# Late chunks of a gate stage in four banks, scan rows turned and loaded at other times, and a last sum moved from VectorE to TensorE and ScalarE

### Which function is being tuned?

```python
xz = in_proj(layernorm(x)); xc, z = split(xz)
xc = silu(depthwise_conv3x3(xc) + conv_b)
xs = [xc by rows, xc by columns, both reversed]            # 4 directions, length L = 16384
x_dbl = einsum('kcd,bkdl->bkcl', x_proj_w, xs)             # per direction: 12 dt rows, 4 B rows, 4 C rows
dts, Bv, Cv = split(x_dbl)
dt = softplus(dt_proj(dts) + bias); A = -exp(A_log)
h_t = exp(dt_t * A) * h_(t-1) + dt_t * B_t * u_t           # 4 states per channel
y_t = sum_n h_t * C_t + D * u_t                            # the four directions are summed
out = x + out_proj(layernorm(y) * silu(z))
```

### What does the change do?

- The x projection gives 84 rows: the four B rows of the column directions that GpSimd uses come a second time, beside the dt rows to be turned. The eight loads that fetched them from DRAM into `turn_in` are gone.
- The last four chunks (29 to 32) of the x projection go to four banks that are free by then and to their own SBUF rows, with no wait for a bank, an evacuation or a store of the two chunks before. ScalarE issues their strips.
- The first loads of the scan (dt rows of six units, B and C rows of four) are issued in the gate stage, and ScalarE's softplus table is loaded at its end.
- The dt turns are at units 1 to 4 (before 2 to 5), the B and C turns at units 12 to 19 (before 6 to 13). Their 12 loads are issued one a unit (before two a unit). In SyncE's order the turn's loads, its stores and the loads of u come after the unit's other loads. Two cuts of u load at unit 21 (before 15), the late u at unit 8.
- In the last pass TensorE adds the y so far into its PSUM sum with an identity matmul, and ScalarE copies the result (before: VectorE added the two).

```diff
@@ gate_and_scan_inputs
+        LATE_XD = CHUNKS - 3
+        late_banks = [xz_ps[0], xz_ps[1], gate_ps, stat_ps]
+        def late_xd(k):
+            i = k.c - LATE_XD
+            return xn[1 - i % 2][0:NXD, i // 2]
+        def store_to_turn(eng, k, rows, stored):
+            lo, hi = 1 if k.is_first else 0, 1 if k.is_last else ROWS
+            strip, first = WW // SEGMENTS, k.s * ROWS - 1
+            for s in range(SEGMENTS):
+                eng.dma_start(scan_ahead.turn_in[TO_TURN * s:TO_TURN * (s + 1), (first + lo) * strip:(first + hi) * strip]
+                              .rearrange("p (h w) -> p h w", w=strip),
+                              rows[NBC:NBC + TO_TURN, lo * WW:hi * WW]
+                              .rearrange("p (h w) -> p h w", w=WW)[:, :, s * strip:(s + 1) * strip]).then_inc(stored, DMA)
...
             def store_xd(k):
+                rows, stored = (late_xd(k), late_stored) if k.c >= LATE_XD else (xd[k.p], xd_stored[k.p])
...
+                if k.c < LATE_XD:
+                    store_to_turn(sp, k, rows, stored)
...
+                if s == CHUNKS + 6:
+                    for p in range(2):
+                        sp.wait_ge(xd_stored[p], XD_DMAS * DMA * ((LATE_XD + 1 - p) // 2))
+                    sp.wait_ge(late_stored, 2 * 2 * DMA)
+                    for x in first_units[3:DTS_DEPTH]:
+                        load_dts(sp, d, scan_ahead, x)
+            sp.wait_ge(late_stored, 4 * 2 * DMA)
+            for x in (first_units[1], first_units[0], first_units[2]):
+                load_dts(sp, d, scan_ahead, x)
...
+            for x in first_units[0:BCS_DEPTH]:
+                load_bcs(sp, d, scan_ahead, x)
+            sp.wait_ge(late_turned, 4 * SEGMENTS * DMA)
...
             def take_xd(k):
                 act.wait_ge(xd_ready, k.c + 1)
-                act.wait_ge(xd_stored[k.p], k.c_pairs * XD_DMAS * DMA)
+                if k.c < LATE_XD:
+                    act.wait_ge(xd_stored[k.p], k.c_pairs * XD_DMAS * DMA)
...
+                        if LATE_XD <= k.back(9).c <= CHUNKS:
+                            turn_late(k.back(9))
...
-            for s in range(CHUNKS + LATE):
+            for s in range(CHUNKS + LATE + 1):
                 step(Chunk(0, 0, s))
+            nc.scalar.preload_act_table_set("softplus")
...
             def x_proj(k):
-                pe.wait_ge(xd_evac, k.c)
+                if k.c == LATE_XD:
+                    pe.wait_ge(x_evac, 2 * CHUNKS)
+                    pe.wait_ge(gate_ready, CHUNKS)
+                    pe.wait_ge(xg_ready, CHUNKS)
+                elif k.c < LATE_XD:
+                    pe.wait_ge(xd_evac, k.c)
@@ selective_scans
-        TURN_AT = list(range(2, 2 + DTS_STEPS + BCS_STEPS))
+        BCS_LOAD_AT = range(BCS_LOADS)
+        TURN_AT = [1, 2, 3, 4] + list(range(12, 12 + BCS_STEPS))
...
             def turn_inputs(n):
-                if n < 2:
-                    for i in range(4 * n, 4 * n + 4):
-                        load_bt_to_turn(*divmod(i, 2))
...
-                for i in range(BCS_LOADS):
-                    if n == i // 2:
+                for i, at in enumerate(BCS_LOAD_AT):
+                    if n == at:
                         load_bcs_to_turn(*divmod(i // 2, 3), i % 2)
...
             for x in ALL:
-                turn_inputs(x.n)
-                stream_u(x.n)
...
                     load_bcs(sp, d, scan_ahead, ALL[x.n + BCS_DEPTH])
+                if x.n != COLUMN_START - BCS_DEPTH:
+                    turn_inputs(x.n)
+                stream_u(x.n)
...
-            def end_y(x):
-                if x.last_pass:
...
-                    nc.vector.tensor_tensor(x.as_y(out_y[x.k % 2][:]), x.as_y(y_ps[:]), x.of_y(y),
-                                            ALU.add).then_inc(y_added, 1)
...
             def take_y(x):
...
+                if x.last_pass:
+                    act.wait_ge(y_summed, x.gives * 2 + 2)
+                    act.wait_ge(y_stored[x.k % 2], (OUT_UNITS // 2 + x.k // 2) * DMA)
+                    nc.scalar.copy(out_y[x.k % 2][:], y_ps[:]).then_inc(y_added, 1)
...
-                    if x.columns:
-                        nc.tensor.matmul(out, ident[:], x.of_y(y), start=True, stop=False)
+                    if not x.begins:
+                        nc.tensor.matmul(x.as_y(out), ident[:], x.of_y(y), start=True, stop=False)
```

More of the change, by code:

```diff
@@ L72 @@
 NDT, NBC = DIRS * RANK, DIRS * 2 * STATES
+TO_TURN = 2 * (RANK + 2)
+NXD = NBC + TO_TURN + 2 * RANK
 LO, HI = 128, 64
@@ L871, in __init__ @@
         self.cb = sb("cb", [LO, 2])
-        self.w_x = sb("w_x", [LO, NBC + NDT])
-        self.w_x_hi = [sb(f"w_x_hi{g}", [2 * HI, NBC + NDT]) for g in range(2)]
+        self.w_x = sb("w_x", [LO, NXD])
+        self.w_x_hi = [sb(f"w_x_hi{g}", [2 * HI, NXD]) for g in range(2)]
         self.w_in_hi = sb("w_in_hi", [P, 2, 2 * HI])
@@ L1428, in __init__ @@
         self.w_loaded = sem("w_loaded")
+        self.dts_loaded = [sem(f"dts_loaded{i}") for i in range(DTS_DEPTH)]
+        self.bcs_loaded = [sem(f"bcs_loaded{i}") for i in range(BCS_DEPTH)]
         self.a_capped = sem("a_capped")
@@ L1433, in __init__, with load_dts, load_bcs @@
             (self.w_dt, "w_dt"), (self.dt_bias, "dt_bias"), (self.a_log, "a_log"), (self.skip, "skip")) for tile in range(2)]
+def load_dts(sp, d, scan_ahead, x):
+    for i, (_, direction, k, _) in enumerate(x.sources):
+        s, at = divmod(k * UNIT, L // SEGMENTS)
+        if x.columns:
+            first = TO_TURN * s + 2 * BY_POOL + RANK * (direction // 2)
+            rows = d["dts_turned"][first:first + RANK, at:at + UNIT]
+        else:
+            rows = d["dts"][direction // 2, :, k * UNIT:k * UNIT + UNIT]
+        sp.dma_start(scan_ahead.dts[x.dts_slot][RANK * i:RANK * (i + 1), :], rows
+                     ).then_inc(scan_ahead.dts_loaded[x.dts_slot], DMA)
+def load_bcs(sp, d, scan_ahead, x):
+    row_rank = 3 * 2 * STATES
+    for i, (_, direction, k, _) in enumerate(x.sources):
+        if x.columns:
+            s, at = divmod(k * UNIT, L // SIDES)
+            rows = d["bcs_turned"][s, :, direction // 2, :, at:at + UNIT]
+        else:
+            rows = d["bcs_rows"][:, 2 * STATES * direction:2 * STATES * (direction + 1), k * UNIT:k * UNIT + UNIT]
+        sp.dma_start(scan_ahead.bcs[x.bcs_slot][row_rank * i:row_rank * (i + 1), :], rows
+                     ).then_inc(scan_ahead.bcs_loaded[x.bcs_slot], DMA)
 def gate_and_scan_inputs(nc, d, ahead, own_ahead, scan_ahead):
@@ L1473, in gate_and_scan_inputs @@
         u_hi = [sb(f"u_hi{p}", [2 * HI, ROWS, WW]) for p in range(2)]
-        xd = [sb(f"xd{p}", [NBC + NDT, NPX]) for p in range(2)]
+        xd = [sb(f"xd{p}", [NXD, NPX]) for p in range(2)]
         bc_rest = sb("bc_rest", [NBC, NPX])
@@ L1529, in gate_and_scan_inputs @@
         REORDERED = OWN + 2
+        first_units = scan_units()[0:DTS_DEPTH]
         def own(m):
@@ L1538, in projected, with bank_of @@
             return 4 * min(q, OWN) + 2 * max(q - OWN, 0)
+        LATE_XD = CHUNKS - 3
+        late_banks = [xz_ps[0], xz_ps[1], gate_ps, stat_ps]
+        late_stored, late_turned = sem("late_stored"), sem("late_turned")
+        def late_xd(k):
+            i = k.c - LATE_XD
+            return xn[1 - i % 2][0:NXD, i // 2]
+        def bank_of(k):
+            return late_banks[k.c - LATE_XD] if k.c >= LATE_XD else xd_ps
+        def store_to_turn(eng, k, rows, stored):
[6 more added lines that the diff above has]
+                              .rearrange("p (h w) -> p h w", w=WW)[:, :, s * strip:(s + 1) * strip]).then_inc(stored, DMA)
         block = ctx.enter_context(nc.Block())
@@ L1577, in store_xd @@
                 px = bass.ds(k.s * NPX + (lo - 1) * WW, (hi - lo) * WW)
+                rows, stored = (late_xd(k), late_stored) if k.c >= LATE_XD else (xd[k.p], xd_stored[k.p])
                 sp.wait_ge(xd_evac, k.c + 1)
[L1579 to L1586, removed]
+                sp.dma_start(d["dts"][:, :, px], rows[NBC + TO_TURN:NXD, lo * WW:hi * WW]).then_inc(stored, DMA)
+                if k.c < LATE_XD:
+                    store_to_turn(sp, k, rows, stored)
+                sp.dma_start(d["bc"][:, px], rows[0:NBC, lo * WW:hi * WW]).then_inc(stored, DMA)
             def store_parts(k):
@@ L1620, in _ @@
                 sp.wait_ge(u_stored[p], DMA * U_DMAS * (PAIRS // 2) + (0 if p else 3 * DMA))
-                sp.wait_ge(xd_stored[p], XD_DMAS * DMA * B * (CHUNKS // 2 + 1 - p))
             for i in range(PARTS_DEPTH):
                 sp.wait_ge(parts_stored[i], DMA * ((B * (CHUNKS + 1) - 1 - i) // PARTS_DEPTH + 1))
+            for x in first_units[0:BCS_DEPTH]:
+                load_bcs(sp, d, scan_ahead, x)
+            sp.wait_ge(late_turned, 4 * SEGMENTS * DMA)
         @block.gpsimd
@@ L1639, in split_rest @@
                 pool.wait_ge(low_ready, k.c)
-                nc.gpsimd.tensor_tensor(bc_rest[:], xd[k.p][0:NBC, :], bc_parts[k.c % PARTS_DEPTH][:, 0],
```

(78 more changed lines are left out.)

### What did one profiled run look like?

One profiled execution on the slowest core, in us unless ns is written; L12 is line 12 of the kernel. 1 busy time (PEld: TensorE's weight loads), 2 busy tenths in 40 slices (PEclk: granted clock), 3 DMA queues, 4 the chain that ended last, 5 costly groups with the idle time before them and its releaser, 6 DMA issues. The chain is left out here.

```text
span 2922.4 us, 31444 instructions; the slowest of 8 cores (2906.3 to 2922.4 us)
## 1 busy us (share of the span) xinstructions
PE 2387.6 (82%) x7654; PEld 1132.6 (39%) x7654; DVE 2491.8 (85%) x2673; ACT 2174.7 (74%) x3224; POOL 2126.2 (73%) x1478
## 2 busy tenths in 40 slices
PE   6999999689999978887763588777888787778868
PEld 3554555445555543332220123333123444444322
DVE  5999999888888726888984799998999999999968
ACT  3888889557777756887754787877777888888833
POOL 4989999545555546777751377998579999999953
PEclk9999999699999988998885699999999888898989
DMA  4242222044545325665434630005511333332258
GB/s 104 81 127 76 82 72 74 10 108 118 127 113 127 98 66 146 168 178 138 124 96 70 134 89 20 16 14 111 166 45 53 91 88 89 93 89 61 74 140 222
DMA packets 206999, 285.00 MB, mean 98 GB/s; under 512 B 48396, under 2 KB 95804, under 8 KB 204228
## 3 DMA queue, kind: packets, MB, share of 16 engines
q1 hardware_dynamic: 206820, 283.00, 37.5%
HBM read 176.05 MB, written 105.10 MB: 96 GB/s over the span
## 5 line engine op out<-in xcount | busy, mean ns | idle before, releaser
L2443 POOL TENSOR_TENSOR d_hc<-d_h,d_hc 128x512 f32<-128x512 f32 (+2 forms) x352 | 548.6, 1565 | 99.5 <-DVE d_h L2491 77.2
L2491 DVE TENSOR_TENSOR_SCAN d_h<-d_da,d_h,d_b_ps 128x512 f32<-128x512 f32 x459 | 565.6, 1267 | 34.6 <-issue 28.9
L2706 PE MATMUL d_y_ps<-d_hc,s_ident 128*128 128x256 f32 (+1 forms) x1152 | 437.6, 507 | 88.3 <-POOL d_hc L2443 86.9
L389 POOL TENSOR_TENSOR a_qk<-a_qk,a_prod 128x512 f32<-128x512 f32 x264 | 335.5, 1271 | 33.0 <-ACT a_prod L664 14.6
L2473 DVE TENSOR_TENSOR d_b_ps<-d_b_ps,d_du 128x1024 f32<-128x1024 f32 (+1 forms) x256 | 292.6, 1143 | 67.9 <-POOL d_du L2420 41.3
L2420 POOL TENSOR_TENSOR d_du<-d_dt,d_u 128x512 f32<-128x512 f32 x164 | 233.3, 1422 | 129.5 <-ACT d_dt L2557 113.2
L2567 ACT ACTIVATE d_da<-d_dt,s_a 128x512 f32<-128x512 f32 x480 | 314.5, 712 | 0.2
L439 DVE SCALAR_TENSOR_TENSOR a_both_acc<-a_raw,a_wdw,a_both_acc 128x512 f32<-128x512 f32 x462 | 309.6, 745 | 0.0
L2706 PEld LDWEIGHTS d_y_ps<-d_hc,s_ident 128*128 128x128 f32 x1152 | 220.7, 208 | 229.1 <-issue 104.2
L788 PE MATMUL a_qkv_ps<-a_x,a_wqkv 96*128 96x512 f32 (+1 forms) x640 | 307.6, 605 | 0.0
L2577 ACT COPY d_hc<-d_c_ps 128x512 f32<-128x512 f32 (+1 forms) x288 | 207.6, 721 | 78.5 <-PE d_c_ps L2666 77.7
(11 more groups left out here) (267 smaller groups left out, 5578.7 us busy)
## 6 DMA issues: line engine op xcount, KB each, us to landing
s_bt<-dts_turned SPq DMA_DIRECT2D x64, 512.0 KB, 5.0
h_x<-x SPq DMA_DIRECT2D x64, 384.0 KB, 4.7
a_x_in<-in_x SPq DMA_DIRECT2D x32, 384.0 KB, 3.8
x<-a_x SPq DMA_DIRECT2D x32, 384.0 KB, 3.0
v<-a_v_raw SPq DMA_DIRECT2D x32, 384.0 KB, 4.3
x<-b_x SPq DMA_DIRECT2D x32, 384.0 KB, 3.4
y<-b_y SPq DMA_DIRECT2D x32, 384.0 KB, 3.5
n_y<-y SPq DMA_DIRECT2D x32, 384.0 KB
```

The source lines that it names most:

```text
L389: ins = nc.gpsimd.tensor_tensor(qk[k.p][:, 0], qk[k.p][:, 0], prod[(k.c * PTAPS + t - 1) % PRODS][:], ALU.add)
L2443: nc.gpsimd.tensor_tensor(c, states, c, ALU.mult).then_inc(hc_ready, 1)
L2491: nc.vector.tensor_tensor_scan(x.run(h[x.p][:, n]), x.run(da_of(x, n)), x.run(bt_of(x)[:, n - x.by_dve] if by_pool else b_ps[:, n]), initi ...
L2706: last = nc.tensor.matmul(out, ident[:], hc_of(x)[:, state], start=(state == 0 and not x.columns), stop=(state == STATES - 1))
```

### How long did it take before?

| | us |
|---|---|
| median of three runs | 2918.78 |
| the profiled execution | 2924.21 |
| span of its slowest core (3); spans of the eight cores | 2922.4; 2906.3 to 2922.4 |
| busy of 2922.4: TensorE, VectorE, ScalarE, GpSimd | 2387.6, 2491.8, 2174.7, 2126.2 |
| VectorE's last instruction in the gate stage starts | 1525.24 |
| first instruction of the scan stage (SyncE, a load of dt rows) | 1554.77 |
| first and last addition of the last pass start | 2686.6, 2800.5 |

### Faster or slower?

The edit saved 1.0% of the run time.

The changed kernel takes 2887.37 us (median of six runs, 2883.6 to 2904.87) beside 2919.1 for the kernel before: 31.7 us less, ratio 0.9898 (95% interval 0.9875 to 0.9921). The profiled execution took 2889.87 us.

The account below looks back on a forecast made before the run. The prediction took VectorE's idle time at the gate-to-scan boundary (36.1 us) and in the first eight scan units (four gaps, 26.4 us) as the bounds; 7 + 21 + 3 - 3 = 28 us gave 2891 us, range 2881 to 2905.

Parts of the forecast that it names:

- The sum: Whole kernel: 7 + 21 + 3 - 3 = 28 us less, 2891 us.
- The four stretches: Gate-to-scan boundary about 7 us, first eight scan units 21, last pass 3, and 3 charged for the late u loads.
- what made a turn wait for the B rows: First eight scan units: ScalarE held softplus back 13.5 us behind a turn for B rows; the change removes their loads.
- what ends the gate stage: Gate stage's end: held by ScalarE's last strips, near 1550.8 and not 1554.8.
- what limits the last pass: Last pass: GpSimd, busy 89.5 of 96 us, lets at most 5 or 6 of 16 us come back.
- The first units: First eight scan units: 21 of the 26.4 us in four VectorE gaps come back.
- Some 5 us had been kept back: First eight scan units: what remains of 26.4 us beyond 21 goes to SyncE's issuing and a store a turn waits for.
- The boundary: Gate stage to scan: earlier stage end, rows lying ready (2.3 us) and a little at the second unit; about 7 us.
- The last pass: Last pass: VectorE loses a 1.03 us addition a unit, ScalarE and TensorE gain work; 3 us counted as gain.
- The columns: Column units: two late cuts of u load at unit 21, three units before the columns; 3 us charged.
- The slower ending: Whole kernel: late u, last pass and returned early gaps together give 2925 us; chance of slower 0.03.
- The rival: Strongest slower way: 15 us waiting for late u, 16 in last pass, most early gaps back; slower had chance 0.03.

### Why was the prediction right, and which terms of it were wrong?

**The main cause.** The kernel went from 2919.1 to 2887.4 us mainly because VectorE no longer stands idle in the first eight scan units: they took 81.8 us before and 57.2 after (means of the cores), 24.6 of the 31.7 us. ScalarE works in program order. Its transposing copies (turns) waited there for DMAs, once 13.5 us for B rows, once 11.4 for B and C rows and 7.5 for turned stores, with the softplus of later units behind them (all on core 3). After the change none of these waits is left on that core.

**Two parts of the change did it, and their effects overlap.** With only the turns of the B and C rows moved to units 12 to 19 in the old kernel, and their twelve loads issued one a unit, these units took 17.5 us less (64.3) and the kernel 18.1 less (2901.9 beside 2920.0). With everything but that move, they took 15.5 us less (66.3), and the kernel 2897.4. Both together gave 24.6 and not 33.0. So the move is worth 17.5 us where it comes first and 9.1 where it comes last, and neither part has a share of its own.

**The sum.** 28 us and 2891 were forecast, 31.7 and 2887 measured. The direction, the place and the main mechanism (an in-order engine waiting at a turn) were right. The nearness of the sum is in part luck. The four stretches it was added up from gave 35.3 us in the traces: two gains were larger than forecast, one was smaller, and a charge of 3 us was not paid. Three readings behind them failed: what made a turn wait for the B rows, what ends the gate stage, and what limits the last pass.

**The first units: 21 us forecast, 24.6 measured.** The forecast was made from core 3, where four gaps of VectorE held 26.4 us; there the units went from 83.7 to 57.2 us, so all of it came back. Some 5 us had been kept back for SyncE's queue and for a turn waiting for a store. Neither cost anything: after the change no turn waits for a DMA in these units. The weight of the B rows was read wrongly. The old trace put 13.5 us down to the B loads. With those eight loads put back into the new kernel, and awaited, the units took 59.0 us instead of 57.2; with nobody waiting, 58.7. In the old kernel with the B and C turns moved, the first turn still waited 10.6 us for B rows. The name in the row is that of the last arrival, and when it arrives depends on what SyncE issues ahead of it. In the means of the cores the last of the eight loads had been issued 34.5 us after the first dt matmul in the old kernel, 31.6 with the B and C turns moved, and 24.7 when they were put back into the new one; the turn's wait was 11.9, 9.9 and 4.5 us. Most of the last step is the earlier start: SyncE began with them 12.9 us after that matmul, and then 6.8, as the 20 loads of the first units' rows no longer stood ahead of them in the scan stage. The eight units take 7.1 us less in the new kernel than in the old one with the B and C turns moved (64.3 to 57.2). The B loads, with the dt turns one unit later, gave back 1.8 of them; how the rest divides between the first rows' earlier loads and SyncE's new order within a unit was not tried.

**Strips are slow loads.** Strips are loads in small pieces. In 25 us of the old kernel where SyncE issues them (1575 to 1600), the view of the DMA queues shows

```profile
DMA packets 6353, 0.96 MB, mean 39 GB/s; under 512 B 6255, under 2 KB 6303, under 8 KB 6349
q1 hardware_dynamic: 6352, 0.95, 44.2%
```

so 44% of the DMA engines' time moved 39 GB/s, in packets of 151 bytes in the mean. In 10 us of the same trace with loads of u (1640 to 1650) nearly all of it moved 248 GB/s, in packets of 4 KB. The Trainium skill, "DMA: Bandwidth & Descriptors" (Specifications), asks for transfers of 512 bytes or more for the line rate; the trace agrees, as 6255 of the 6353 packets were smaller.

**The boundary: about 7 us forecast, 5.7 measured.** The prediction had the end of the gate stage held by ScalarE's last strips. It was not: on core 3 the last strip was issued at 1542.7, and SyncE was still issuing eight loads of B and C rows, from 1542.7 to 1548.5. With the six loads of units 1 to 3 taken back to the scan stage, the first matmul came 23.3 us after the last convolution instead of 27.3, and only then did SyncE wait for ScalarE's strips, by 0.3 us. The prediction had counted those loads as a gain only; they also lengthen the stage. Two errors met here. With the strips last, the scan stage began 22.8 us after the last convolution on core 3, where 25.6 had been forecast for it; in the changed kernel the loads put it at 27.3. The rest of the step held: the first matmul starts as soon as the stage does, and the first scan comes 7.9 us behind it, not 9.0.

**The last pass: 3 us forecast, 5.0 measured, with another engine in charge.** GpSimd was named as the next limit, with at most 5 or 6 us to gain. After the change it was busy 92.1 of 96 us and TensorE 96.0 of 96, and VectorE waited 8.5 us for TensorE. TensorE's added matmul reads y 64 columns apart and takes 1028 ns an instruction, the others of its size 594. With neighbouring columns in its place, which are other pixels' y, it took 611 ns and the pass 110.7 us instead of 115.1, with GpSimd the busiest engine (93.7 of 96). So the pass gave 5.0 us and would have given 9.4 without the strided read: the limit was wrongly named, and the room beside GpSimd was put too low. The Trainium skill, "SBUF — State Buffer" (Door 1: The DMA port swizzle), says that SBUF serves lines of 16 bytes and that each access in a new line pays; the two durations agree with it, and no run here tries other strides.

**The columns: 3 us charged, none measured.** Two cuts of u load at unit 21 instead of 15, three units before the columns, and units 24 to 55 took 235.4 us beside 235.5. On core 3 the last of them landed at 1743.0, ahead of the first scan of unit 24 at 1749.2.

**The slower ending.** The rival put 15 us on the late u loads, 16 on the last pass and most of the early gaps back on SyncE's queue. All three failed: 0.1 us less, 5.0 less, 24.6 less. The last pass came nearest to it, with TensorE busy all the time.

### What carries over to other kernels?

A copy that waits for a DMA on an in-order engine holds back everything behind it: place it by when its loads can have landed, count what stands ahead of them in the queue, and move it where its result is just early enough. A wait's row names the last arrival and not what made it late; what that load costs is known only when it alone is put back or taken away. When two parts of a change work on the same gaps, measure each both alone and as the last one: here one part gave 17.5 us alone and 9.1 on top of the other. Before work moves to an engine that looks free, price it by the operand's stride, for here the same matmul cost 1.7 times as much.

### What did the runs show of the hardware?

An fp32 matmul instruction of 128 x 512 took 594 to 611 ns at full granted clock with neighbouring columns and 1028 ns with columns of the moving operand 64 elements apart. The time that SyncE spends on issuing the same kind of load varies widely. In the early units of the changed kernel nine issues took 3.5 to 6.8 us each, and each of them stood right behind a load of strips for a turn, which itself took 0.7; the median load of dt rows took 0.45. These two rows are of core 3 (start, us):

```profile
1556.54 0.72 SPq L2345 DMA_DIRECT2D d_u<-bcs_rows  x1
1557.30 6.56 SPq L1448 DMA_DIRECT2D s_dts<-dts  x2
```

The first of these two dt loads took 6.1 us of the 6.56, and the same load issued at 1541.6 had taken 0.4. So the place right behind a load of small pieces is where SyncE loses its time in these units. Why it does is not shown here.
